# Expert weights spread by broadcast DMAs instead of matmuls, with a third gate bank

## The chip, the cores and the metric

One Trainium2 chip; the kernel runs on 8 of its cores at once, and each core works alone on one batch row, a stream of 512 tokens by 128 channels. A core has five instruction streams that run side by side and wait for each other through semaphores: TensorE (PE in the rows: matmuls, with its weight loads as PEld), VectorE (DVE), ScalarE (ACT), GpSimd (POOL) and SyncE (SP), which here only issues DMAs. TensorE writes to PSUM, eight banks of 128 partitions by 512 floats; everything else lives in SBUF. The metric is the device time in microseconds (us) of the slowest core.

## The reference

Four residual stages in a row, each on the LayerNorm of the stream:

```python
x = x + mamba_two_layers(layernorm(x))
x = x + ffn(layernorm(x))
x = x + attention(layernorm(x))
x = x + ffn(layernorm(x))

def ffn(x):                                   # 8 experts, F = 344, top 2
    logits = x @ Ws + bs
    topk_w, topk_idx = top_k(logits, 2)
    topk_w = softmax(topk_w)
    combine = sum(one_hot(topk_idx, 8) * topk_w[..., None], axis=1)
    h = silu(einsum('td,edf->tef', x, Wg)) * einsum('td,edf->tef', x, Wu)
    return einsum('ted,te->td', einsum('tef,efd->ted', h, Wd), combine)
```

Mamba is a selective scan over time (256 inner channels, 16 states). Attention is causal with ALiBi, 16 heads of 8 channels, over all 512 tokens. All is float32; the kernel reaches that on TensorE by splitting an operand into a high and a low part and adding three products.

## The kernel before

The 512 tokens are worked in two chunks of 256. The order is: Mamba in four units (two layers by two chunks) of eight state pairs each, called ("m", 0) to ("m", 3); FFN tiles 0 and 1 (the two chunks), called ("f", 0) and ("f", 1); attention in two halves of 32 steps, ("a", 0) and ("a", 1); FFN tiles 2 and 3.

Every expert is computed for every token, and the combine weight is multiplied in before the down projection. An FFN tile has 11 steps of 256 hidden channels by 256 tokens: eight steps are one expert's first 256 channels each, three "mixed" steps hold the 88 left over of all experts. The steps are counted through, g = 0 to 43. One step runs over the engines thus:

- TensorE (`pe_gate_up`): six matmuls for the gate into bank `G[g % 2]`; then the combine weights of that step's expert, one row of 256 tokens, spread over all 128 partitions by a matmul with a selector (`sel8`, L997; two matmuls with `selm` in a mixed step, L1001) into bank `CB`; then six matmuls for the up projection into `U[g % 2]`; then the six down matmuls of step g - 3 (L968 to L973).
- ScalarE: `act_silu_gate` (L1011) writes SiLU of the gate bank to the buffer `sg`; `act_hi` takes the high part of the hidden tile.
- VectorE: `dve_hidden` multiplies `sg` by the spread row (L1028, called the scaling here, semaphore `s1_done`) and then by the up bank (L1032, `prod_done`).
- GpSimd: `pool_lo` takes the low part (L1037).

The spread matmul of step g waits for the scaling of step g - 1, since there is one `CB` bank; the gate of step g waits for the SiLU of step g - 2. The combine weights themselves come from a chain that runs beside the steps of the tile before: LayerNorm (`..._moments`, `..._rstd`, `..._apply`), transpose (`pe_fx`, L857), logits, top 2 (`dve_route_a`, `act_route`, `dve_route_b`), a transpose to experts by tokens (`pe_ct`), and a copy to `cc` as a high part (`act_cc`, L943) and a low part (`dve_cc`, L948). `rstd` is three Newton steps on few values. Where a LayerNorm is marked "newton" VectorE does them, three instructions each; where it is marked "pool" GpSimd does them, four each, with the apply. The attention's second LayerNorm and that of FFN tile 2 are marked "pool".

What sets the order of the work beside the steps is a table written by hand, `PLACES`: for each engine and loop it lists at which place of the loop which step is issued. On TensorE a place p stands behind the matmuls of step p, on ScalarE behind SiLU of p and the high part of p - 1, on GpSimd behind the low part of p; on VectorE a place p stands behind the hidden pair of step p, and p - 0.5 ahead of it. Each engine runs its list in order; a step that waits holds up all behind it.

In attention, row maxima of four steps (a quad) are taken on VectorE (L1212), which frees the score banks for the next quad's scores (L1201); ScalarE takes the exponentials, TensorE transposes them (L1261) and multiplies by the values (L1296).

## Time and profile before

| | |
|---|---|
| runs of the kernel | 394.17 us median of 3 (390.1 to 397.2) |
| profiled execution | 393.91 us, span of its slowest core (core 6) 392.1 us |
| spans of the eight cores | 384.3 to 392.1 us |
| TensorE busy | 326.1 us, 83% of the span |
| VectorE busy | 289.0 us, 74% |
| ScalarE busy | 236.1 us, 60% |
| GpSimd busy | 188.0 us, 48% |
| DMA moved | 7.64 MB |

The profile is of core 6. Busy time is the union of an engine's instructions, and recorded matmuls overlap. In a row of the timeline stand the start, the duration, the engine, the source line and the operation with the tiles it writes and reads (a tile's name can be that of a buffer used again); in brackets behind it, the idle time before it and what ended that. By the timeline the scan ends near 171 us, FFN tiles 0 and 1 run to about 240, attention to 331, FFN tiles 2 and 3 to 388.5, and the output store ends the span.

### The profile page before, as it was taken

How to read it: one execution, taken by the hardware profiler on the slowest of the kernel's cores; microseconds unless marked ns; L12 is line 12 of the kernel's file. 1: busy time of each engine (PE TensorE's matmuls, PEld its weight loads, DVE VectorE, ACT ScalarE, POOL GpSimd, SP SyncE). 2: the span in 40 equal slices, each digit the busy share in tenths (PEclk: the TensorE clock that was granted, in tenths of full speed). 3: DMA queues.
4: the chain of work that ended last, by engine and by line, in shares of the span. 5: the costliest groups of instructions: out<-in, count | busy, mean ns of one | idle time of the engine just before them, and what ended most of it. 6: DMA issues, size and time to landing. Idle time of an engine off the chain costs nothing. (4 is left out here: it accounts for less than half of the span.)

```text
span 392.1 us, 6185 instructions; the slowest of 8 cores (384.3 to 392.1 us)
## 1 busy us (share of the span) xinstructions
PE 326.1 (83%) x2028; PEld 246.8 (63%) x2028; DVE 289.0 (74%) x713; ACT 236.1 (60%) x476; POOL 188.0 (48%) x185
## 2 busy tenths in 40 slices
PE   8989686988798757787999897588887887999995
PEld 6765343744565423367989795255565656899994
DVE  7779999999978999967865745344476474797662
ACT  1379865886678745414489545356577567555552
POOL 1048799449765986107379554411002200344553
PEclk9999999989898978899899996556599669999999
DMA  7300111101110110002100000000000000000000
GB/s 150 102 2 3 38 40 43 40 0 41 42 41 0 41 42 0 0 0 75 28 3 0 3 0 3 0 0 3 1 2 2 0 3 2 1 2 3 13 2 13
DMA packets 4305, 7.64 MB, mean 19 GB/s; under 512 B 425, under 2 KB 2089, under 8 KB 4274
## 3 DMA queue, kind: packets, MB, share of 16 engines
q1 hardware_dynamic: 4274, 7.25, 6.5%
q8 instruction: 16, 0.26, 0.3%
q14 instruction: 15, 0.12, 0.1%
HBM read 6.99 MB, written 0.26 MB: 18 GB/s over the span
## 5 line engine op out<-in xcount | busy, mean ns | idle before, releaser
L1037 POOL TENSOR_TENSOR hidden_lo<-hidden,hidden_hi 128x512 fp32r<-128x512 f32 x44 | 56.7, 1290 | 91.7 <-ACT hidden_hi L1016 91.6
L726 POOL TENSOR_TENSOR drive_then_state<-dtu,b_rows 128x1024 f32<-128x1024 f32 x31 | 73.2, 2364 | 43.9 <-ACT b_rows L679 42.8
L735 DVE TENSOR_TENSOR_SCAN drive_then_state<-bank,drive_then_state 128x256 f32<-128x256 f32 x128 | 82.6, 702 | 2.8 <-ACT bank L689 2.6
L689 ACT ACTIVATE bank<-dt,a_neg 128x256 f32<-128x256 f32 x128 | 54.9, 467 | 20.1 <-DVE drive_then_state L735 19.7
L667 PE MATMUL bank<-state_c,ident 128*128 128x512 f32 x128 | 65.0, 629 | 0.0
L644 PE MATMUL bank<-bc_split,row_select 128*128 128x256 f32 x128 | 39.2, 394 | 22.0 <-DVE state_c L744 20.6
L954 PE MATMUL bank<-ffn_xT_hi,ffn_w_hi 128*128 128x256 f32 x176 | 51.7, 294 | 0.0
L955 PE MATMUL bank<-ffn_xT_hi,ffn_w_lo 128*128 128x256 f32 x176 | 49.9, 284 | 0.0
L956 PE MATMUL bank<-ffn_xT_lo,ffn_w_hi 128*128 128x256 f32 x176 | 49.9, 283 | 0.0
L1016 ACT ACTIVATE hidden_hi<-hidden 128x512 fp32r<-128x512 f32 x44 | 27.8, 631 | 36.2 <-PE bank L973 34.2
L1028 DVE TENSOR_TENSOR silu_gate<-silu_gate,bank 128x512 f32<-128x512 f32 x44 | 30.2, 685 | 24.6 <-ACT silu_gate L1011 24.6
L644 PEld LDWEIGHTS bank<-bc_split,row_select 128*128 128x128 f32 x128 | 21.9, 195 | 41.8 <-DVE state_c L744 26.0
L1261 PE MATMUL bank<-ident,probs 128*128 128x128 f32 x160 | 35.1, 347 | 9.7 <-ACT probs L1218 9.5
L744 DVE TENSOR_TENSOR state_c<-drive_then_state,bank 128x1024 f32<-128x1024 f32 x32 | 38.6, 1206 | 3.3 <-PE bank L644 3.1
L1218 ACT ACTIVATE probs<-probs,neg_max 128x128 f32<-128x128 f32 (+3 forms) x64 | 34.3, 555 | 9.4 <-DVE neg_max L1212 9.1
L1212 DVE CUSTOM_DVE_ANT_0 probs<-bank,alibi 128x128 f32<-128x128 f32 (+3 forms) x64 | 29.5, 486 | 9.3 <-PE bank L1201 9.2
L1261 PEld LDWEIGHTS bank<-ident,probs 128*128 128x128 f32 x160 | 23.6, 176 | 17.2 <-ACT probs L1218 16.4
L1011 ACT ACTIVATE silu_gate<-bank 128x512 f32<-128x512 f32 x44 | 26.1, 593 | 13.5 <-PE bank L956 13.4
L954 PEld LDWEIGHTS bank<-ffn_xT_hi,ffn_w_hi 128*128 128x128 f32 x176 | 33.7, 191 | 0.5 <-issue 0.4
L955 PEld LDWEIGHTS bank<-ffn_xT_hi,ffn_w_lo 128*128 128x128 f32 x176 | 33.8, 192 | 0.2 <-issue 0.2
L956 PEld LDWEIGHTS bank<-ffn_xT_lo,ffn_w_hi 128*128 128x128 f32 x176 | 33.7, 191 | 0.0
L1032 DVE TENSOR_TENSOR hidden<-bank,silu_gate 128x512 f32<-128x512 f32 x44 | 30.5, 692 | 4.0
(233 smaller groups left out, 641.7 us busy)
## 6 DMA issues: line engine op xcount, KB each, us to landing
ffn_w_raw<-in_wffn SPq DMA_DIRECT2D x11, 384.0 KB, 3.3
w_in<-in_win SPq DMA_DIRECT2D x2, 256.0 KB, 4.2
probs<-in_wqk SPq DMA_DIRECT2D x1, 512.0 KB, 3.7
row_params<-in_rows SPq DMA_DIRECT2D x1, 396.0 KB
stream<-in_x SPq DMA_DIRECT2D x2, 128.0 KB, 3.9
w_out<-in_wout SPq DMA_DIRECT2D x1, 256.0 KB
probs<-in_rel SPq DMA_DIRECT2D x1, 256.0 KB, 3.7
out_x<-stream SPq DMA_DIRECT2D x2, 128.0 KB, 1.8
```

Of the source, the lines that this page charges most:

```text
L644: m = e.matmul(bank[:, i * C:(i + 1) * C], id2[:, n:n + 1].to_broadcast([P, P]), bc[:, k % 2, :], start=True, stop=True)
L667: m = e.matmul(Y[:], ident[:], hc[:, g % 2, i, :], start=(j == 0 and i == 0), stop=(j == PAIRS - 1 and i == 1))
L689: m = e.activation(DECAY[i][:, hh * C:(hh + 1) * C], dt[:, k % 2, hh, :], ACT.Exp, scale=aneg[:, n:n + 1])
L726: e.tensor_tensor(pair[:, :, :, 1:], over_n, over_h, ALU.mult).then_inc(drive_done, 1)
L735: m = e.tensor_tensor_scan(row[:, 1:], DECAY[i][:, hh * C:(hh + 1) * C], row[:, 1:], start, ALU.mult, ALU.add)
L744: e.tensor_tensor(hc[:, g % 2].rearrange("p n (h t) -> p n h t", h=H), pair, over_h, ALU.mult).then_inc(cmul_done, 1)
L954: e.matmul(out_, w[0], xh[:, q, :], start=start, stop=False)
L955: e.matmul(out_, w[1], xh[:, q, :], start=False, stop=False)
L956: return e.matmul(out_, w[0], xl[:, q, :], start=False, stop=stop)
L1037: e.tensor_tensor(hl[:, g % 2, :], hf[:, g % 3, :], f32(hh_[:, g % 2, :]), ALU.subtract).then_inc(lo_done, 1)
L1218: e.activation(pn[:, a % 4, 0:n], pn[:, a % 4, 0:n], ACT.Exp, bias=nm[:, a:a + 1], scale=-1.0).then_inc(aexp_done, 1)
L1261: m = e.transpose(TR[batch % 2][:, at + kb * P:at + (kb + 1) * P], pn[:, a % 4, kb * P:(kb + 1) * P], ident[:])
```

## The change

The combine weights are no longer spread by matmuls. `act_cc` copies them to SBUF as plain floats, and a new function on the DMA queue, `sp_rows`, stores them to DRAM (8 KB a tile) and reads them back broadcast over the partitions into `rows_of`, 14 rows of 256 tokens: four DMAs of two rows for the eight own steps, and 13 for the parts of the six mixed rows. The buffer `rows_of` lies over Mamba weights that are no longer used by then. Selectors, low part and bank `CB` go; the freed bank becomes a third gate bank, and the gate of step g waits for the scaling of step g - 3. SiLU is written in place to its gate bank, and the scaling reads that bank and the row in SBUF. The LayerNorm of the second attention half and of FFN tile 2 go from GpSimd to VectorE in single Newton steps. Several places in `PLACES` move with this. In the setup the second input projection of the first unit stands ahead of the first, and small constants are built elsewhere. The diff, cut to its core:

```diff
-        ("f", 0): ((-0.5, "dve_yg", 3), (0.5, "dve_post_moments", 3), (3, "dve_post", 3), (3, "dve_ffn_moments", 1),
...
+        ("f", 0): ((-0.5, "dve_yg", 3), (0.5, "dve_post_moments", 3), (2, "dve_post", 3), (3, "dve_ffn_moments", 1),
...
-        ("f", 0): ((0, "pool_post_rstd", 0), (1, "pool_post_rstd", 1), (1, "pool_post_rstd", 2), (8, "pool_att_weights"),
+        ("f", 0): ((0, "pool_post_rstd", 0), (0, "pool_post_rstd", 1), (1, "pool_post_rstd", 2), (8, "pool_att_weights"),
...
-        cc = sb("combine_split", [P, 2, C], F32R)
-        sel8, selm = sb("expert_select", [P, E_], F32R), sb("mixed_select", [P, MIXED * P], F32R)
-        sg = sb("silu_gate", [P, 2, BANK])
-        hf = sb("hidden", [P, 3, BANK])
+        combine_dram = nc.dram_tensor("combine_kept", (TILES, E_, C), F32, kind="Internal").ap()
+        ccf = sb("combine_T", [E_, 2, C])
+        rows_of = sb("combine_rows", [P, ROWS, C])
+        work = sb("gated_and_hidden", [P, 5, BANK])
+        sg, hf = work[:, 0:2, :], work[:, 2:5, :]
...
-        G, U, O, CB = (banks[0], banks[2]), (banks[1], banks[3]), banks[4], banks[5]
+        G, U, O = (banks[0], banks[2], banks[5]), (banks[1], banks[3]), banks[4]
...
-            wait(e, cb_done, FP * (t - 1))
...
-        def dve_cc(e, t):
-            b = scratch_of(("ct", t))
-            e.wait_ge(cch_done, t + 1)
-            e.tensor_tensor(cc[32:40, t % 2, :], b.bank[0:E_, 0:C], f32(cc[0:E_, t % 2, :]), ALU.subtract).then_inc(cc_done, 1)
+            wait(e, s1_done, FP * (t - 1))
+            e.activation(ccf[:, t % 2, :], b.bank[0:E_, 0:C], ACT.Copy).then_inc(cct_done, 1)
+
+        def sp_rows(e, t):
+
+            e.wait_ge(cct_done, t + 1)
+            e.dma_start(combine_dram[t], ccf[:, t % 2, :]).then_inc(rows_kept, 16)
+            e.wait_ge(rows_kept, 16 * (t + 1))
+            for r in range(0, ROWS, 2):
+                step = r + 1 if r < E_ else E_ + (r - E_) // 2
+                wait(e, s1_done, FP * (t - 1) + step + 1)
+                if r < E_:
+                    src = combine_dram[t:t + 1, r:r + 2, :].rearrange("o r t -> o (r t)").to_broadcast([P, 2 * C])
+                    e.dma_start(rows_of[:, r:r + 2, :].rearrange("p r t -> p (r t)"), src).then_inc(rows_loaded[r // 2], 16)
+                    continue
+                for n in (r, r + 1):
+                    for first, end, expert in row_parts(n):
+                        src = combine_dram[t, expert:expert + 1, :].to_broadcast([end - first, C])
+                        e.dma_start(rows_of[first:end, n, :], src).then_inc(rows_loaded[r // 2], 16)
 
...
-                e.wait_ge(cc_done, t + 1)
...
-            wait(e, silu_done, g - 1)
+            wait(e, s1_done, g - 2)
             for i in range(2):
-                m = three(e, G[g % 2][:, i * C:(i + 1) * C], pe_pair_weights("gate", p, i), t % 2)
+                m = three(e, G[g % 3][:, i * C:(i + 1) * C], pe_pair_weights("gate", p, i), t % 2)
             m.then_inc(gate_done, 1)
-            wait(e, s1_done, g)
-            if p < E_:
-                m = e.matmul(CB[:, 0:C], sel8[:, p:p + 1].to_broadcast([P, P]), cc[:, t % 2, :], start=True, stop=True)
-            else:
-                for i in range(2):
-                    at = (2 * (p - E_) + i) * P
-                    m = e.matmul(CB[:, i * C:(i + 1) * C], selm[:, at:at + P], cc[:, t % 2, :], start=True, stop=True)
-            m.then_inc(cb_done, 1)
             wait(e, prod_done, g - 1)
             for i in range(2):
...
         def act_silu_gate(e, g):
             e.wait_ge(gate_done, g + 1)
-            wait(e, prod_done, g - 1)
-            e.activation(sg[:, g % 2, :], G[g % 2][:], ACT.Silu).then_inc(silu_done, 1)
+            e.activation(G[g % 3][:], G[g % 3][:], ACT.Silu).then_inc(silu_done, 1)
...
             e.wait_ge(silu_done, g + 1)
-            e.wait_ge(cb_done, g + 1)
+            if g == FP * CH:
+                e.wait_ge(pv_done, CH * AT // G4)
+            r = p - p % 2 if p < E_ else 2 * p - E_
+            e.wait_ge(rows_loaded[r // 2], 16 * (1 if p < E_ else len(row_parts(r) + row_parts(r + 1))) * (t + 1))
             if p < E_:
-                rowsp = CB[:, 0:C].rearrange("p (o t) -> p o t", o=1).to_broadcast([P, 2, C])
+                rowsp = rows_of[:, p:p + 1, :].to_broadcast([P, 2, C])
             else:
-                rowsp = CB[:].rearrange("p (o t) -> p o t", o=2)
+                rowsp = rows_of[:, 2 * p - E_:2 * p - E_ + 2, :]
             sg2 = sg[:, g % 2, :].rearrange("p (o t) -> p o t", o=2)
-            e.tensor_tensor(sg2, sg2, rowsp, ALU.mult).then_inc(s1_done, 1)
+            e.tensor_tensor(sg2, G[g % 3][:].rearrange("p (o t) -> p o t", o=2), rowsp, ALU.mult).then_inc(s1_done, 1)
             e.wait_ge(up_done, g + 1)
...
+            sp_rows(sp, 0)
             sp.wait_ge(stream_done, SC * UNITS)
...
+            for t in range(1, TILES):
+                sp_rows(sp, t)
```

On TensorE, between the gate and the up matmuls of an own step of tile 3 (the same in every own step), before:

```order
L955 MATMUL bank<-ffn_xT_hi,ffn_w_lo 128x256
L956 MATMUL bank<-ffn_xT_lo,ffn_w_hi 128x256
L997 MATMUL bank<-combine_split,expert_select 128x256
L954 MATMUL bank<-ffn_xT_hi,ffn_w_hi 128x256
L955 MATMUL bank<-ffn_xT_hi,ffn_w_lo 128x256
```

and now:

```order
L976 MATMUL bank<-ffn_xT_hi,ffn_w_lo 128x256
L977 MATMUL bank<-ffn_xT_lo,ffn_w_hi 128x256
L975 MATMUL bank<-ffn_xT_hi,ffn_w_hi 128x256
L976 MATMUL bank<-ffn_xT_hi,ffn_w_lo 128x256
L977 MATMUL bank<-ffn_xT_lo,ffn_w_hi 128x256
```

The spread between gate (up to L956) and up is gone.

On VectorE in tile 0, from the pair of hidden step 3 on (`silu_gate`, then `hidden`), before:

```order
L1028 TENSOR_TENSOR silu_gate<-silu_gate,bank 128x512
L1032 TENSOR_TENSOR hidden<-bank,silu_gate 128x512
L799 SCALAR_TENSOR_TENSOR stream<-bank,ln_out_rstd,mamba_residual 128x128 x2
L142 BN_STATS ffn_ln_bn<-stream 128x6 x2
L145 BN_AGGR ffn_ln_mean_var<-ffn_ln_bn 128x2 x2
L153 TENSOR_SCALAR bank<-ffn_ln_mean_var 128x2
L155 TENSOR_SCALAR ffn_ln_half_var_y<-bank 128x2
L157 TENSOR_SCALAR bank<-ffn_ln_half_var_y 128x2
L200 SCALAR_TENSOR_TENSOR ffn_ln_var_y<-ffn_ln_mean_var,bank 128x2
L202 SCALAR_TENSOR_TENSOR ffn_ln_half_var_y<-ffn_ln_var_y,bank 128x2
```

and now, from the pair of step 2 to that of step 4 (both tiles are `gated_and_hidden`):

```order
L1042 TENSOR_TENSOR gated_and_hidden<-bank,combine_rows 128x512
L1046 TENSOR_TENSOR gated_and_hidden<-bank,gated_and_hidden 128x512
L814 SCALAR_TENSOR_TENSOR stream<-bank,ln_out_rstd,mamba_residual 128x128 x2
L1042 TENSOR_TENSOR gated_and_hidden<-bank,combine_rows 128x512
L1046 TENSOR_TENSOR gated_and_hidden<-bank,gated_and_hidden 128x512
L159 BN_STATS ffn_ln_bn<-stream 128x6 x2
L162 BN_AGGR ffn_ln_mean_var<-ffn_ln_bn 128x2 x2
L170 TENSOR_SCALAR bank<-ffn_ln_mean_var 128x2
L172 TENSOR_SCALAR ffn_ln_half_var_y<-bank 128x2
L174 TENSOR_SCALAR bank<-ffn_ln_half_var_y 128x2
L1042 TENSOR_TENSOR gated_and_hidden<-bank,combine_rows 128x512
L1046 TENSOR_TENSOR gated_and_hidden<-bank,gated_and_hidden 128x512
```

The residual add that waits for `ln_out_rstd` from GpSimd stood behind the pair of step 3 and now stands ahead of it; of the norm that follows, only the moments are left ahead of step 4's pair.

On VectorE in the first half of attention, at the row maxima (`neg_max`) of the second quad, before:

```order
L1212 ISA probs,neg_max<-bank,alibi 128x256
L1212 ISA neg_max 128x1
L142 BN_STATS att_ln_bn<-stream 128x6 x2
L145 BN_AGGR att_ln_mean_var<-att_ln_bn 128x2 x2
L153 TENSOR_SCALAR att_ln_guess<-att_ln_mean_var 128x2
L155 TENSOR_SCALAR att_ln_half_var_y<-att_ln_guess 128x2
L157 TENSOR_SCALAR att_ln_guess<-att_ln_half_var_y 128x2
L1212 ISA probs,neg_max<-bank,alibi 128x256
L1212 ISA neg_max 128x1
L1212 ISA probs,neg_max<-bank,alibi 128x128
L1212 ISA neg_max 128x1
L1135 TENSOR_TENSOR att_xT_lo<-bank,att_xT_hi 128x256
```

and now:

```order
L221 SCALAR_TENSOR_TENSOR att_ln_guess<-att_ln_half_var_y,att_ln_guess 128x2
L217 SCALAR_TENSOR_TENSOR att_ln_var_y<-att_ln_mean_var,att_ln_guess 128x2
L219 SCALAR_TENSOR_TENSOR att_ln_half_var_y<-att_ln_var_y,att_ln_guess 128x2
L221 SCALAR_TENSOR_TENSOR att_ln_guess<-att_ln_half_var_y,att_ln_guess 128x2
L1220 ISA probs,neg_max<-bank,alibi 128x256
L1220 ISA neg_max 128x1
L217 SCALAR_TENSOR_TENSOR att_ln_var_y<-att_ln_mean_var,att_ln_guess 128x2
L219 SCALAR_TENSOR_TENSOR att_ln_half_var_y<-att_ln_var_y,att_ln_guess 128x2
L221 SCALAR_TENSOR_TENSOR att_ln_rstd<-att_ln_half_var_y,att_ln_guess 128x2
L230 TENSOR_SCALAR ffn_normed<-stream,att_ln_mean_var,att_ln_rstd 128x128 x2
L1220 ISA probs,neg_max<-bank,alibi 128x256
L1220 ISA neg_max 128x1
```

The moments were followed by the last maximum of the quad, the norm itself being GpSimd's; now three Newton steps, with a maximum between the second and the third, and the apply to `ffn_normed` stand ahead of it.

## Rows read from the trace of the kernel before

**Rows 1.** Span and mean granted clock of two cores.
```profile
core 0: 384.3 us, clock 0.936
...
core 6: 392.1 us, clock 0.895
```

**Rows 2.** Stretches of core 6: busy us of PE, PEld, DVE, ACT, POOL; granted clock.
```profile
201.00:207.00 6.00, 5.83 (x48) 5.59 (x48) 2.88 (x5) 5.66 (x11) 6.00 (x7) 1.00 0.01 3
240.00:285.00 45.00, 35.20 (x212) 23.81 (x212) 20.05 (x95) 23.17 (x57) 8.89 (x26) 0.54 0.00 1
350.00:355.00 5.00, 4.39 (x38) 4.17 (x37) 4.75 (x13) 2.59 (x6) 2.56 (x3) 1.00 0.00 0
375.00:380.00 5.00, 5.00 (x44) 5.00 (x44) 3.18 (x6) 2.46 (x4) 2.78 (x3) 1.00 0.00 0
```

**Rows 3.** The row-spreading matmuls: ns of one (min/median/max), first and last start.
```profile
L997 PE MATMUL bank<-combine_split,expert_select x32: 280/282/414, 172.3 to 375.9; 128*128 128x256 f32 x32
...
L1001 PE MATMUL bank<-combine_split,mixed_select x24: 276/282/389, 194.8 to 382.9; 128*128 128x256 f32 x24
```

**Rows 4.** Timeline, TensorE, tile 3: start, us, engine, line, operation.
```profile
371.39 0.28 PE L997 MATMUL bank<-combine_split,expert_select 128*128 128x256 f32 x1
371.50 0.28 PE L954 MATMUL bank<-ffn_xT_hi,ffn_w_hi 128*128 128x256 f32 x1
```

**Rows 5.** VectorE: the weights' correction, first scalings of tiles 1 and 3.
```profile
166.12 0.41 DVE L948 TENSOR_TENSOR combine_split<-bank,combine_split 8x256 fp32r<-8x256 f32 x1
...
204.75 0.69 DVE L1028 TENSOR_TENSOR silu_gate<-silu_gate,bank 128x512 f32<-128x512 f32 x1 [0.86 <-ACT silu_gate L1011]
...
360.78 0.69 DVE L1028 TENSOR_TENSOR silu_gate<-silu_gate,bank 128x512 f32<-128x512 f32 x1 [0.88 <-ACT silu_gate L1011]
```

**Rows 6.** Waits of TensorE, 170 to 236: us in total, times, longest.
```profile
PE bank L997 <- DVE silu_gate L1028: 4.2, 6, 1.9
```

**Rows 7.** VectorE, tile 0, from hidden step 3 to step 6.
```profile
180.36 0.69 DVE L1032 TENSOR_TENSOR hidden<-bank,silu_gate 128x512 f32<-128x512 f32 x1
182.04 0.61 DVE L799 SCALAR_TENSOR_TENSOR stream<-bank,ln_out_rstd,mamba_residual 128x128 f32<-128x128 f32 x2 [0.99 <-POOL ln_out_rstd L196]
...
184.08 0.16 DVE L200 SCALAR_TENSOR_TENSOR ffn_ln_var_y<-ffn_ln_mean_var,bank 128x2 f32<-128x2 f32 x1
...
184.54 0.69 DVE L1028 TENSOR_TENSOR silu_gate<-silu_gate,bank 128x512 f32<-128x512 f32 x1
...
187.08 0.60 DVE L213 TENSOR_SCALAR ffn_normed<-stream,ffn_ln_mean_var,ffn_ln_rstd 128x128 f32<-128x128 f32 x2
...
190.37 0.69 DVE L1028 TENSOR_TENSOR silu_gate<-silu_gate,bank 128x512 f32<-128x512 f32 x1 [0.79 <-ACT silu_gate L1011]
```

**Rows 8.** DMA issues: KB each, us from issue to landing.
```profile
ffn_w_raw<-in_wffn SPq DMA_DIRECT2D x11, 384.0 KB, 3.3
...
out_x<-stream SPq DMA_DIRECT2D x2, 128.0 KB, 1.8
```

**Rows 9.** ScalarE: the copy of the combine weights, tiles 1 and 3.
```profile
200.32 0.36 ACT L943 ACTIVATE combine_split<-bank 8x256 fp32r<-8x256 f32 x1
...
354.74 0.37 ACT L943 ACTIVATE combine_split<-bank 8x256 fp32r<-8x256 f32 x1 [0.31 <-PE bank L936]
```

**Rows 10.** GpSimd, the LayerNorm in attention.
```profile
251.58 1.58 POOL L213 TENSOR_SCALAR ffn_normed<-stream,att_ln_mean_var,att_ln_rstd 128x128 f32<-128x128 f32 x2
```

**Rows 11.** TensorE around it.
```profile
248.19 0.81 PE L1201 MATMUL bank<-qk_parts 32*128 32x128 f32 x4
...
253.22 0.69 PE L1123 MATMUL bank<-ident,ffn_normed 128*128 128x128 f32 x2 [3.02 <-POOL ffn_normed L213]
```

**Rows 12.** VectorE: the last row maximum of the quad.
```profile
248.03 0.43 DVE L1212 CUSTOM_DVE_ANT_0 probs<-bank,alibi 128x256 f32<-128x256 f32 x1
```

**Rows 13.** TensorE at the LayerNorm of FFN tile 2.
```profile
301.72 0.44 PE L1201 MATMUL bank<-qk_parts 32*128 32x384 f32 x1 [0.72 <-DVE neg_max L1212]
...
306.20 0.45 PE L857 MATMUL bank<-ident,ffn_normed 128*128 128x128 f32 x2
```

129 lines of the change are left out of this document (65 added, 64 removed).

## Prediction

> **What bounds the kernel now.** I read the cores first: the run ends with its slowest core, core 6, at 392.1 us and a mean granted clock of 0.895, while core 0 ends at 384.3 us with 0.936 [rows 1]. So some 8 us between cores of one run hang on the clock alone, and a change worth less than that moves the time only if it moves every core. The profiled execution took 393.91 us, which is 1.8 us outside the span and 0.3 us under the median of the runs, 394.17; I sum against 393.91. Two per cent (7.9 us) is about what a measurement of this kernel can tell from no change: its three runs spread over 7.1 us.
>
> Next I read busy time by stretch on core 6 [rows 2], because the limits differ. In the last FFN tile (375 to 380) TensorE is busy 5.00 of 5 us: what it doesn't have to issue there is gained one for one. Towards the end of tile 2 (350 to 355) VectorE is busy 4.75 of 5 us, TensorE 4.39. In tile 1 (201 to 207) GpSimd is busy 6.00 of 6 and ScalarE 5.66, with alibi and weight splits for the attention placed there. In the first half of attention (240 to 285) the granted clock is 0.54, TensorE's lower level (1.2 GHz) nearly throughout, and no engine is full: chains between engines set the pace.
>
> **The change, part by part.**
>
> The row-spreading matmuls go: 32 with one and 24 for the mixed steps, 56 in all [rows 3]. One is recorded at 282 ns, but matmuls overlap: the next starts 0.11 to 0.12 us after it [rows 4], so one costs 0.118 us of issue, 14 a tile 1.65 us, all four tiles 6.6 us. In tile 3 all of it lies on the path: **-1.65 us**. Tile 2 is held by VectorE, which loses its correction of the combine weights (0.41 us [rows 5]) and nothing else; the bounds are 0 and -1.65, and I take **-0.65**, near the 0.41, since TensorE still has gaps there that the norm chain sets.
>
> Tiles 0 and 1: what the third gate bank frees. Today the spread waits until VectorE has scaled the step before, 4.2 us in six waits of the line for whole rows [rows 6]. Those waits vanish by name, but what made them is VectorE being late, and it stays late. The order below it decides. Before, the hidden pair of step 3 ends at about 181.0 and VectorE then waits 0.99 us for GpSimd's last norm step, until 182.04 [rows 7]. After, the residual add that needs that step stands before hidden step 3 instead of behind it. GpSimd's total work up to there is the same (one low-part subtraction and two norm steps change places), so the add still starts near 182.0, and step 3's pair runs 182.7 to 184.1 instead of ending at 181.0: 3.1 us late. From there the lateness is eaten by what was waited for or is now further back. The moments cost about 1.4 us, so step 4 starts near 185.5 (before 184.54); two single norm steps of 0.59 us before step 5 instead of one batch of three make it 0.5 late; the third norm step and the apply of 0.60 put step 6 at 190.8, against 190.37 [rows 7]. So VectorE leaves step 6 about 0.45 us late, and the transposes of the second chunk's normed input come about 3 us later than before, with the routing behind them. The combine weights of tile 1 are copied at the same place 9, so some 0.8 us later, and their rows must then go through DRAM. Tile 1 cannot catch up fully, since ScalarE and GpSimd are nearly full [rows 2]. I take **+0.9**, bounds -1 (VectorE was not what held step 6, and the issue time of 28 spreads, 3.3 us, comes through in part) and +2.
>
> The DRAM trip. The queue stores 8 KB, waits for it, then issues 4 pair broadcasts of 256 KB and 13 part broadcasts, in series. The nearest rows: a store of 128 KB lands 1.8 us after issue, a load of 384 KB 3.3 us [rows 8]. I take both as they stand, since no shorter ones are recorded: the first pair is there 5.1 us after the copy. The bounds are 3.4, if a store's time goes with its size (8 KB in 0.1 us), and 9, if 128 reads of one DRAM row behave worse. The Trainium skill, "DMA: Bandwidth & Descriptors", section "Anatomy of one DMA — SWDGE (gpsimd) path", speaks against the short end and against this change: a DMA has a fixed cost of about 2 us whatever its size, mostly the receipt of the write, worst when it goes to HBM. By the short end tile 1 would not wait at all, some 0.5 off the sum; by the page the sum stays as it is.
>
> Who waits for it: hidden step 0 of each tile. For tiles 0 and 2 the copy lies well ahead, two places before the scan's last pair and five steps before attention's end. In tile 1 it ends at 200.7 now [rows 9], 201.5 after; the rows are there at 206.6, and the first scaling, at 204.75 now [rows 5], waits until then, about 1.4 us. For tile 3 the copy at 354.74 [rows 9] moves one place back, about 2.3 us, less the 0.65 gained: it ends near 356.8, and the rows are there at 361.9. The first scaling of tile 3 starts at 360.78 now [rows 5], 360.1 after the gain: VectorE is 1.8 us late. TensorE does not feel it: with three gate and two up banks it can issue two steps more (4.5 us) before an up matmul needs that hidden step. So **0**, bounds 0 and +2.5 a tile; in tile 1 the same wait is inside the +0.9. Queued behind the waiting scaling on VectorE are only the next hidden steps; behind the broadcasts on the DMA queue stand the attention weights (needed after 182) and the output store, neither short of time.
>
> The first attention LayerNorm from GpSimd to VectorE. Today GpSimd works it off, ending at 253.16 with an apply of 1.58 us [rows 10], and TensorE waits 3.02 us for it [rows 11]. On VectorE it is three steps of 0.59 (184.08 to the next instruction at 184.54 shows three instructions at about 0.19) and an apply of 0.60 [rows 7], together 2.4 us. That looks like a gain of 3.0, but these now stand between the row maxima of the second quad of attention, before the last one, at 248.03 today [rows 12]. The score matmuls [rows 11] write banks which those maxima free, and the transposes in front of TensorE's wait need them: both come 2.3 us later. They ended at 250.2 (253.22 less 3.02), so 252.6 now, with the norm long done: **-0.55**, bounds -3.0 and +0.5.
>
> The FFN norm of tile 2, the same way. Here GpSimd's 5 us are hidden: the transposes at 306.20 wait for nothing [rows 13]. On VectorE the 2.4 us land between maxima for which TensorE already waits 0.72 us [rows 13]; I take a little under half, since TensorE's queue there also holds transposes and value matmuls that wait for no maximum: **+1.0**, bounds 0 and +2.4; less 0.2 for the correction of tile 2, half of 0.41.
>
> At nothing: the SiLU result stays in its bank (the scaling then reads bank and buffer instead of buffer and bank, one operand of each as now); the selectors of the setup, under TensorE's input matmuls; the two input projections that swap, both needed; the correction of tile 0 (0.41 us on VectorE, between scans), bounds -0.45 and +0.9.
>
> Sum: 0.9 - 0.55 + 0.8 - 0.65 - 1.65 = -1.15, so 393.91 - 1.15 = **392.8 us**.
>
> **The rivals.**
>
> A, the banks really decouple. For it: TensorE's waits in tiles 0 and 1 are on the scaling, 4.2 us in six on one line alone [rows 6]. Then 4.2 of waits and 3.3 of issue less 2 for the late norm give -5.5 there, the attention norm its whole -3.0, tiles 2 and 3 -2.3 with the second norm's +0.8: 393.9 - 10 = 384. Against: the full engines of [rows 2]. A half of it, 388 to 389, is as likely as the whole.
>
> B, the clock. Removing a 3 us wait in the half-clock stretch, or adding one elsewhere, may change when it rises; core 0 shows what a higher clock gives: 384.3 against 392.1 [rows 1]. If the slowest core gained half of that: 389.
>
> C, the rows come late, which ends slower. One mechanism: a trip of 9 us rather than 5.1, in tiles 1 and 3, where the copy ends only 3 to 4 us ahead of the first use [rows 5, 9]. It decides from about 8 us on, those 3 to 4 and TensorE's run-ahead of 4.5, and each us beyond counts in both tiles. At 9 us tile 3 loses 9 - 3.3 - 4.5 = 1.2; tile 1, whose run-ahead is partly used up by the late order, 3: 392.8 + 4.2 = 397. For it: all 128 partitions read the same 2 KB, which no row shows. Against: 384 KB land in 3.3 us [rows 8].
>
> D, the order in tile 0: step 3, held for 3 us, leaves TensorE idle, and its granted clock falls to the lower level. A step's 18 matmuls at 0.118 us take 2.1 us, and 4.2 there; one and a half such steps are +3: 396.
>
> E, the new third bank and rows are never late and TensorE saves nothing since VectorE is the limit everywhere but in tile 3: 394, inside my forecast.
>
> **How the numbers follow.** My forecast with E (389.5 to 396) 0.50; A 0.22, half of it below 386; B 0.08; C 0.10; D 0.10. Range: the sum's own bounds are 387 and 399 (lower ends -1 in the first tiles, -3.0, -0.2, -3.3; upper ends +2, +0.5, +2.2 and +2.5 for late rows, less 1.65); with A's upper half taken in, **385.0 to 398.5**. Faster by over 2% (below 386.3) needs nearly all of A or A with B: 0.20. Slower by over 2% (above 401.8) needs C and D together: 0.05. The rest, 0.75, is within 2%.
>
> **What would show it.** In tile 3 the steps should come 0.12 to 0.24 us closer, with TensorE still full. In tile 0 VectorE should wait some 3 us for GpSimd's norm before hidden step 3. The wait of 3.02 us on GpSimd in attention should be replaced by a wait for maxima of about 2.3. The first scaling of tiles 1 and 3 should wait 1 to 2 us for a DMA; waits of over 4 us there, with TensorE idle, would mean C. No idle TensorE in tile 0 at all would mean A. What would make the whole wrong is a granted clock that differs over attention by more than 0.1.

## The result, and the profile after

The changed kernel takes 404.3 us (median of 4 runs, 401.95 to 407.77), the kernel before 394.01 beside it: a ratio of 1.0301 [1.0226, 1.0377]. It is slower, where 392.8 us and no measurable change were forecast. The profiled execution took 401.95 us, that of before 393.91. Ratios in this document are of mean times and leave out slow executions (the cores of one die longer at a lower clock than the other's, or over 1.5% above the fastest of the kernel), so they differ a little from those of the medians, which are over all; the stage numbers of `e_alltab` and `g_old` are from such an execution.

By core, span and mean granted clock of the changed kernel; the cores that answer to [rows 1] and the slowest:

```profile
core 0: 397.2 us, clock 0.899
...
core 4: 400.2 us, clock 0.884
...
core 6: 394.9 us, clock 0.899
```

Every core is later (the mean of the eight spans goes from 387.6 to 396.0) and no core reaches the 0.936 of before. To see where, I took on each core the start of every SiLU (one a hidden step, 11 a tile: 0 to 10 are tile 0, 11 to 21 tile 1, then attention, 22 to 32 tile 2, 33 to 43 tile 3) and the median over the cores of the time between two of them. These times, in us, tell the stages apart:

| from SiLU to SiLU | before | after | difference | forecast |
|---|---|---|---|---|
| start to 0 (the scan) | 172.46 | 174.06 | +1.60 | 0 |
| 0 to 11 (tile 0) | 30.57 | 34.69 | +4.12 | } +0.9 |
| 11 to 21 (tile 1) | 30.79 | 33.32 | +2.53 | } for both |
| 21 to 22 (attention) | 94.62 | 94.58 | -0.04 | -0.55 + 1.0 - 0.2 |
| 22 to 33 (tile 2) | 26.73 | 27.75 | +1.02 | -0.65 |
| 33 to 43 (tile 3) | 22.88 | 21.63 | -1.25 | -1.65 |

The sum is +8.0, as far apart as the two profiled executions. Below, core 4 of the changed kernel, stage by stage.

**The scan's end.** Timeline of the changed kernel, ScalarE, VectorE and TensorE at the last pair (start, us, engine, line, operation; the wait before it in brackets):

```profile
164.61 0.37 ACT L952 ACTIVATE combine_T<-bank 8x256 f32<-8x256 f32 x1 [5.29 <-PE bank L945]
164.90 1.65 ACT L714 ACTIVATE bank<-dt,a_neg 128x256 f32<-128x256 f32 x4
...
165.85 2.67 DVE L750 TENSOR_TENSOR_SCAN drive_then_state<-bank,drive_then_state 128x256 f32<-128x256 f32 x4 [1.37 <-ACT bank L714]
...
169.69 0.50 PE L669 MATMUL bank<-bc_split,row_select 128*128 128x256 f32 x2 [2.94 <-DVE state_c L759]
170.03 5.29 PE L692 MATMUL bank<-state_c,ident 128*128 128x512 f32 x8
```

and of the kernel before, ScalarE and TensorE on the same core:

```profile
159.00 0.37 ACT L943 ACTIVATE combine_split<-bank 8x256 fp32r<-8x256 f32 x1 [1.18 <-PE bank L936]
...
164.90 0.50 PE L644 MATMUL bank<-bc_split,row_select 128*128 128x256 f32 x2 [2.06 <-DVE state_c L744]
165.25 3.60 PE L667 MATMUL bank<-state_c,ident 128*128 128x512 f32 x8
```

ScalarE works its queue off in order. The copy of the combine weights waits 5.29 us for its transpose, and all four decays (L714) of the last pair stand behind it; so VectorE's scan waits 1.37 us for the decays and TensorE 2.94 us for the scan. Before, only two decays stood behind the copy, it waited 1.18 us, and VectorE's scan did not wait; TensorE did, but 2.06 us. The eight matmuls behind TensorE's wait then took 5.29 us instead of 3.60. The other cores show the same: the copy waits 5.1 to 6.4 us with four decays behind it, before 1.2 or 2.9 us with two. Core 4 was the earliest core before (SiLU 0 at 169.59, where the median is 172.46).

**Tile 0.** GpSimd, VectorE and TensorE of the changed kernel, from the norm in front of hidden step 3 to the second chunk's transposes (L866) and logits (L885):

```profile
185.32 0.61 DVE L814 SCALAR_TENSOR_TENSOR stream<-bank,ln_out_rstd,mamba_residual 128x128 f32<-128x128 f32 x2 [2.55 <-POOL ln_out_rstd L213]
...
192.88 1.60 DVE L230 TENSOR_SCALAR ffn_normed<-stream,ffn_ln_mean_var,ffn_ln_rstd 128x128 f32<-128x128 f32 x2
193.14 1.26 POOL L1051 TENSOR_TENSOR hidden_lo<-gated_and_hidden,hidden_hi 128x512 fp32r<-128x512 f32 x1 [1.14 <-ACT hidden_hi L1027]
194.40 0.68 DVE L1042 TENSOR_TENSOR gated_and_hidden<-bank,combine_rows 128x512 f32<-128x512 f32 x1
...
194.53 0.69 PE L866 MATMUL bank<-ident,ffn_normed 128*128 128x128 f32 x2 [2.82 <-DVE ffn_normed L230]
195.97 1.02 PE L885 MATMUL bank<-params,ffn_xT 128*128 128x8 f32 x4 [0.75 <-ACT ffn_xT L874]
...
197.42 0.41 PE L977 MATMUL bank<-ffn_xT_lo,ffn_w_hi 128*128 128x256 f32 x1
197.63 0.41 PE L975 MATMUL bank<-ffn_xT_hi,ffn_w_hi 128*128 128x256 f32 x1
```

The same transposes on core 4 of the kernel before:

```profile
184.82 0.44 PE L857 MATMUL bank<-ident,ffn_normed 128*128 128x128 f32 x2 [0.65 <-DVE ffn_normed L213]
```

Busy us of PE, PEld, DVE, ACT, POOL in stretches of the same core, then the granted clock; the last one answers to the last of [rows 2]:

```profile
190.00:196.00 6.00, 2.41 (x15) 1.81 (x15) 5.45 (x16) 2.40 (x5) 2.55 (x2) 0.87 0.11 36
196.00:201.00 5.00, 5.00 (x23) 5.00 (x24) 2.13 (x8) 0.58 (x1) 0.00 (x0) 0.50 0.00 0
...
375.00:380.00 5.00, 5.00 (x44) 5.00 (x43) 3.81 (x7) 2.70 (x6) 3.20 (x3) 1.00 0.29 89
```

TensorE's queue is in order too: the next steps' matmuls stand behind the transposes, which wait 2.82 us, before 0.65, for a norm that was late. After that wait the clock is at its lower level (1.2 GHz, granted 0.50), and matmuls start every 0.21 us instead of the 0.12 of [rows 4]; ScalarE and GpSimd starve. The first six steps (SiLU 0 to 6) had gained 1.96 us; the next four (6 to 10) take 17.77 us instead of 11.83. In the rows the norm's apply shows an accident: its second half ends within 0.1 us of GpSimd's subtraction, at 194.4.

**The rows through DRAM.** ScalarE's copy, the queue's store and broadcasts, VectorE's first scaling and TensorE in tile 1; then the first scaling of tile 3 (these answer to [rows 5, 9]):

```profile
206.77 0.37 ACT L952 ACTIVATE combine_T<-bank 8x256 f32<-8x256 f32 x1 [0.38 <-PE bank L945]
207.17 0.29 SPq L957 DMA_DIRECT2D combine_kept<-combine_T  x1
210.14 1.84 SPq L964 DMA_DIRECT2D combine_rows<-combine_kept  x3
214.62 0.69 DVE L1042 TENSOR_TENSOR gated_and_hidden<-bank,combine_rows 128x512 f32<-128x512 f32 x1 [4.26 <-DMA combine_rows<-combine_kept]
216.15 0.38 PE L975 MATMUL bank<-ffn_xT_hi,ffn_w_hi 128*128 128x256 f32 x1 [2.28 <-DVE gated_and_hidden L1046]
...
367.15 0.27 SPq L957 DMA_DIRECT2D combine_kept<-combine_T  x1
368.46 1.77 SPq L964 DMA_DIRECT2D combine_rows<-combine_kept  x4
372.09 0.69 DVE L1042 TENSOR_TENSOR gated_and_hidden<-bank,combine_rows 128x512 f32<-128x512 f32 x1 [2.55 <-DMA combine_rows<-combine_kept]
```

From the copy's end to the scaling it is 7.5 us in tile 1 and 5.0 in tile 3 (by core, 6.3 to 8.5 in tile 1 and 4.6 to 6.4 in tile 3). In tile 1 TensorE feels it, 2.28 us. In tile 3 TensorE stays full on six cores, whose scaling starts 1.5 to 1.9 us behind the end of SiLU; on cores 0 and 7 it starts 3.2 and 3.3 us behind, TensorE waits 1.09 and 1.21 us, and the tile takes 22.96 and 23.09 us, as long as before, instead of some 21.6. On core 0:

```profile
370.67 0.39 PE L975 MATMUL bank<-ffn_xT_hi,ffn_w_hi 128*128 128x256 f32 x1 [1.09 <-DVE gated_and_hidden L1046]
```

**Attention.** TensorE's waits around the two LayerNorms that moved; ahead of them, late in tile 1, the apply of attention's first norm and the transposes that wait for it (L1131):

```profile
228.53 1.60 DVE L230 TENSOR_SCALAR ffn_normed<-stream,att_ln_mean_var,att_ln_rstd 128x128 f32<-128x128 f32 x2
...
230.18 0.44 PE L1131 MATMUL bank<-ident,ffn_normed 128*128 128x128 f32 x2 [2.82 <-DVE ffn_normed L230]
...
259.32 0.47 PE L1209 MATMUL bank<-qk_parts 32*128 32x128 f32 x1 [0.98 <-DVE neg_max L1220]
...
309.27 0.43 PE L1209 MATMUL bank<-qk_parts 32*128 32x384 f32 x1 [0.72 <-DVE neg_max L1220]
310.98 0.68 PE L1209 MATMUL bank<-qk_parts 32*128 32x384 f32 x1 [1.28 <-DVE neg_max L1220]
```

The 3.02 us of [rows 11] are 0.98 now; the 0.72 of [rows 13] is there again, with 1.28 behind it.

### The profile page after: what moved, and what is told of

It reads as the page before. It is cut to its first block and busy times, and to the rows that moved or that the text cites. A ratio compares the mean times of both kernels' runs of the same rounds, so it can differ in the third digit from the quotient of the medians.

```text
span 400.2 us, 6079 instructions; the slowest of 8 cores (391.1 to 400.2 us)
## 1 busy us (share of the span) xinstructions
PE 325.0 (81%) x1972; PEld 245.3 (61%) x1972; DVE 290.2 (73%) x721; ACT 235.6 (59%) x476; POOL 179.0 (45%) x154
## 5 line engine op out<-in xcount | busy, mean ns | idle before, releaser
L1051 POOL TENSOR_TENSOR hidden_lo<-gated_and_hidden,hidden_hi 128x512 fp32r<-128x512 f32 x44 | 56.8, 1291 | 132.6 <-ACT hidden_hi L1027 132.6
L692 PE MATMUL bank<-state_c,ident 128*128 128x512 f32 x128 | 67.0, 645 | 0.0
L714 ACT ACTIVATE bank<-dt,a_neg 128x256 f32<-128x256 f32 x128 | 54.8, 467 | 17.7 <-DVE drive_then_state L750 17.4
L669 PE MATMUL bank<-bc_split,row_select 128*128 128x256 f32 x128 | 39.6, 398 | 23.5 <-DVE state_c L759 22.1
L975 PE MATMUL bank<-ffn_xT_hi,ffn_w_hi 128*128 128x256 f32 x176 | 52.8, 300 | 4.3 <-DVE gated_and_hidden L1046 4.3
L1042 DVE TENSOR_TENSOR gated_and_hidden<-bank,combine_rows 128x512 f32<-128x512 f32 x44 | 30.3, 689 | 30.8 <-ACT bank L1022 23.8
L1027 ACT ACTIVATE hidden_hi<-gated_and_hidden 128x512 fp32r<-128x512 f32 x44 | 27.6, 628 | 35.4 <-PE bank L994 21.9
L975 PEld LDWEIGHTS bank<-ffn_xT_hi,ffn_w_hi 128*128 128x128 f32 x176 | 34.7, 197 | 5.8 <-DVE gated_and_hidden L1046 5.3
L1022 ACT ACTIVATE bank<-bank 128x512 f32<-128x512 f32 x44 | 25.6, 581 | 17.0 <-PE bank L977 16.7
L976 PEld LDWEIGHTS bank<-ffn_xT_hi,ffn_w_lo 128*128 128x128 f32 x176 | 34.8, 197 | 0.2 <-issue 0.2
L977 PEld LDWEIGHTS bank<-ffn_xT_lo,ffn_w_hi 128*128 128x128 f32 x176 | 34.6, 196 | 0.0
L692 PEld LDWEIGHTS bank<-state_c,ident 128*128 128x128 f32 x128 | 24.4, 209 | 16.2 <-issue 15.6
## 6 DMA issues: line engine op xcount, KB each, us to landing
row_params<-in_rows SPq DMA_DIRECT2D x1, 396.0 KB
```

Of the source, the lines that this page charges most:

```text
L669: m = e.matmul(bank[:, i * C:(i + 1) * C], id2[:, n:n + 1].to_broadcast([P, P]), bc[:, k % 2, :], start=True, stop=True)
L692: m = e.matmul(Y[:], ident[:], hc[:, g % 2, i, :], start=(j == 0 and i == 0), stop=(j == PAIRS - 1 and i == 1))
L714: m = e.activation(DECAY[i][:, hh * C:(hh + 1) * C], dt[:, k % 2, hh, :], ACT.Exp, scale=aneg[:, n:n + 1])
L975: e.matmul(out_, w[0], xh[:, q, :], start=start, stop=False)
L976: e.matmul(out_, w[1], xh[:, q, :], start=False, stop=False)
L977: return e.matmul(out_, w[0], xl[:, q, :], start=False, stop=stop)
```

## The experiments

My theory after the result: the order is to blame. Each engine works its queue off in order, the entries that the change moved put a step ahead of others that could run, and each idle stretch of TensorE is paid for again by the lower clock. The rivals: (R1) the rows come late through DRAM, (R2) the data path itself is slower, so that the old order would be no help, (R3) the norms on VectorE.

**Orders put back.** `e_tile0`: the changed kernel with the entries of tile 0 of before.

```diff
-        ("f", 0): ((0, "pe_out", 3), (6, "pe_fx", 1), (6, "pe_logits", 1), (9, "pe_ct", 1),),
+        ("f", 0): ((0, "pe_out", 3), (5, "pe_fx", 1), (6, "pe_logits", 1), (9, "pe_ct", 1),),
...
-                   (4, "dve_ffn_rstd", 1, 0), (4, "dve_ffn_rstd", 1, 1), (5, "dve_ffn_rstd", 1, 2), (5, "dve_ffn_apply", 1),
+                   (3.5, "dve_ffn_rstd", 1, 0), (4, "dve_ffn_rstd", 1, 1), (4.5, "dve_ffn_rstd", 1, 2), (4.5, "dve_ffn_apply", 1),
...
```

> The changed kernel with the table entries of FFN tile 0 alone put back on all engines (transposes of the normed input at place 5 and logits at 6 instead of both at 6; the residual add behind step 3 again). Theory T1, the order: in the changed kernel TensorE stands 2.8 us at the transposes and 0.75 at the logits behind them and runs the next steps at its lower clock. So SiLU 6 to SiLU 10 should fall from 17.8 us to 13 or less, SiLU 0 to 6 should give back up to 2 us of what it had won (14.5, 16.4 before), and the whole should be 3 to 5 us faster than the changed kernel, some 400 us. Theory T2, the data path (DRAM trip, rows, third bank): within 1 us of the changed kernel, SiLU 6 to 10 still above 16.

402.63 us, 1.025 [1.0172, 1.0327]. SiLU 6 to 10 is back at 12.27 us, but 4 to 6 grow from 6.66 to 10.10: the transposes, now one place earlier, wait there instead. So the first six steps give back 3.4 us (17.89 from SiLU 0 to 6), more than the 2 expected, and tile 0 gains 2.3 us net; the wait has moved, not gone. By time the run is not told apart from the changed kernel, as the intervals overlap.

`e_scan`: the changed kernel with the last scan unit's entries of before.

```diff
-                   (3.5, "act_split", 10), (5, "act_route", 0), (6, "act_cc", 0),),
+                   (3.5, "act_split", 10), (5.25, "act_route", 0), (6.25, "act_cc", 0),),
...
-                   (2.75, "dve_ffn_finish", 0), (4, "dve_fx", 0), (4.5, "dve_route_a", 0), (5.5, "dve_route_b", 0),
+                   (2.75, "dve_ffn_finish", 0), (4, "dve_fx", 0), (4.75, "dve_route_a", 0), (5.75, "dve_route_b", 0),
```

> The changed kernel with the entries of the last scan unit alone put back (copy of the combine weights at place 6.25, routing at 4.75, 5.25 and 5.75). T1: the copy at place 6 stands ahead of the decays of the next pair on ScalarE, so SiLU 0 should come 1.5 us earlier than in the changed kernel (median of the cores 172.5 instead of 174.1), and the whole 1 to 2 us. T2: SiLU 0 stays at 174, since there the rows' broadcasts run.

396.86 us, 1.011 [1.0032, 1.0188]. SiLU 0 comes at 171.59 instead of 174.06, so these quarter places (the copy, and the routing ahead of it) cost 2.5 us of the scan. The whole falls by more, some 7.5 us by the ratios and 5.5 by the mean span of the cores (see `h_scan`).

`e_alltab`: all entries of before on the new data path, the norms in attention back on GpSimd.

```diff
-                   (3.5, "act_split", 10), (5, "act_route", 0), (6, "act_cc", 0),),
...
+                   (3.5, "act_split", 10), (5.25, "act_route", 0), (6.25, "act_cc", 0),),
...
-        ("f", 2): ((1, "act_yx", 1), (6, "act_fx", 3), (8, "act_route", 3), (9, "act_cc", 3),),
+        ("f", 2): ((1, "act_yx", 1), (5, "act_fx", 3), (7, "act_route", 3), (8, "act_cc", 3),),
...
-        ffn_ln = LayerNorm("ffn_ln", sb, sem, ("act", "newton", "newton", "newton"), eps, (stats_home(6), stats_home(6), None, stats_home(6)))
+        ffn_ln = LayerNorm("ffn_ln", sb, sem, ("act", "newton", "pool", "newton"), eps, (stats_home(6), stats_home(6), None, stats_home(6)))
...
```

> The new data path alone: rows through DRAM, SiLU in place, third gate bank, but every table entry from the scan's end on as in the kernel before, and the two LayerNorms on GpSimd again. T1: the lost time was order, so 391 to 396 us: tile 3 still 1.6 us faster by its 14 matmuls, tile 1's first scaling 1 to 3 us late for the rows. T2: 401 or more, with the wait for the rows in tile 1 above 5 us.

395.24 us, 1.0082 [1.0035, 1.0128]: most of the loss is order and the place of the two norms, but not all. TensorE at the transposes of tile 0 in this kernel, and a matmul behind them:

```profile
184.87 0.62 PE L876 MATMUL bank<-ident,ffn_normed 128*128 128x128 f32 x2 [4.59 <-DVE ffn_normed L230]
...
185.93 0.41 PE L985 MATMUL bank<-ffn_xT_hi,ffn_w_hi 128*128 128x256 f32 x1
```

Freed of the spreads, TensorE comes to the transposes sooner and waits 4.59 us for the same norm, then runs at the lower level again (granted 0.70 from 186 to 190). What the data path saved ahead of a fixed place is given back at that place.

`e_oldpath`: the kernel before with the changed entries of the scan's end and of tiles 0 and 2 (its own correction of the weights stays).

```diff
-        ("f", 0): ((0, "pe_out", 3), (5, "pe_fx", 1), (6, "pe_logits", 1), (9, "pe_ct", 1),),
+        ("f", 0): ((0, "pe_out", 3), (6, "pe_fx", 1), (6, "pe_logits", 1), (9, "pe_ct", 1),),
...
-                   (3.5, "act_split", 10), (5.25, "act_route", 0), (6.25, "act_cc", 0),),
+                   (3.5, "act_split", 10), (5, "act_route", 0), (6, "act_cc", 0),),
...
```

> The kernel before (matmul spread, two gate banks) with the changed kernel's entries of the last scan unit and of tiles 0 and 2. T1: slower than the kernel before by 5 to 9 us, some 400 to 403, with TensorE standing 2 to 3 us at the transposes of the normed input in tile 0 and SiLU 6 to 10 above 15 us. T2: within 1.5 us of the kernel before.

Inconclusive as a time: its four runs spread from 394.95 to 419.77 us, too far for a ratio. In the profiled one (394.95) SiLU 0 comes at 176.12, 3.7 us late, and 6 to 10 take 13.24 us, only 1.4 more and not the 15 expected; at the transposes TensorE waits at most 0.25 us there, not 2 to 3. In this one execution the order hurts the scan in both data paths, and tile 0 mainly in the new one.

**Clock, rows, norm, banks.** `f_clock`: the changed kernel with 20 idle matmuls into a free bank, in TensorE's wait of tile 0; their result is used by nothing.

```diff
+            if t == 1:
+                s2.claim(e, ("lg", 1))
+                for _ in range(20):
+                    e.matmul(s2.bank[:, 0:C], WH[:, 0, 0:P], xh[:, 0, :], start=True, stop=True)
             e.wait_ge(ffn_ln.done, ffn_ln.all_done(t))
```

> The changed kernel with 20 dummy matmuls in TensorE's queue ahead of the transposes of tile 0, into a scratch bank that is free there: they fill most of the 2.8 us in which TensorE stands there, and change nothing else. Theory C, the lower clock after the wait is a large part of tile 0's loss: the clock stays at 1.0 from 194 to 203 us, SiLU 6 to 10 falls from 17.8 to 14 or 15, the whole by 3 to 4 us. Rival, the wait itself is the loss and the clock costs little: SiLU 6 to 10 stays above 17.

398.94 us, 1.0214 [1.0132, 1.0296]. The stretch of core 4 behind the transposes, as above:

```profile
196.00:201.00 5.00, 5.00 (x43) 5.00 (x44) 3.02 (x12) 3.14 (x7) 1.30 (x1) 1.00 0.00 0
```

The clock stays at its upper level, 43 matmuls run where there were 23, and SiLU 6 to 10 take 15.30 us by the median instead of 17.77. So it is on five cores; on cores 0, 3 and 5 the clock was 0.66 in their stretch and the stage took 16.67 us, while the changed kernel has 0.50 to 0.56 and 17.5 to 17.9 us on all eight. So 2.5 of that stage's 5.9 us excess are the clock, and the rest goes with the wait, which is as long as it was. By time the run is not told apart from the changed kernel, as the intervals overlap.

`f_stale`: tiles 1 and 3 read the rows that the tile before stored, so their tokens get other tokens' weights while the transfers stay as many and as large.

```diff
+            late = t % 2
...
+            sp_spread(e, t, t - late)
...
+        def sp_spread(e, t, kept):
...
-                    src = combine_dram[t:t + 1, r:r + 2, :].rearrange("o r t -> o (r t)").to_broadcast([P, 2 * C])
+                    src = combine_dram[kept:kept + 1, r:r + 2, :].rearrange("o r t -> o (r t)").to_broadcast([P, 2 * C])
...
```

> The changed kernel, but tiles 1 and 3 take the rows that the tile before them stored, so that the broadcasts can start before their own weights are known: the tokens of these tiles get other tokens' combine weights, the transfers are the same in number and size. Theory R, late rows cost in tile 1: no wait for a DMA in tile 1, SiLU 10 to 21 falls from 36.4 to about 33, as in the kernel before; tile 3 unchanged, since TensorE does not feel its wait; the whole 2.5 to 4 us faster. Rival, the rows' lateness is hidden by the third bank: tile 1 within 1 us.

396.76 us, 1.0132 [1.0086, 1.0178]. No scaling waits for a DMA, and SiLU 12 to 14 fall from 7.25 to 4.78 (before 5.27), but 14 to 21 stay at 24.58 (before 22.84), so tile 1 as a whole falls by 1.7. The ratio falls by more, some 6.6 us, where 2.5 to 4 were expected: the mean span of the cores falls by 4.4 us, and the slowest core stands 2.5 us above that mean where it stood 5.8. In tile 3 all eight cores take 21.6 us, cores 0 and 7 too. So R1 is a real part, small in the stages' medians and over half of the loss in the time of the slowest core.

`f_chain`: `e_alltab` with the last Mamba LayerNorm on VectorE and the FFN norm drawn ahead.

```diff
-        ("f", 0): ((-0.5, "dve_yg", 3), (0.5, "dve_post_moments", 3), (3, "dve_post", 3), (3, "dve_ffn_moments", 1),
+        ("f", 0): ((-0.5, "dve_yg", 3), (0.5, "dve_post_moments", 3), (1, "dve_post", 3), (1, "dve_ffn_moments", 1),
...
-        ("f", 0): ((0, "pool_post_rstd", 0), (1, "pool_post_rstd", 1), (1, "pool_post_rstd", 2), (8, "pool_att_weights"),
+        ("f", 0): ((8, "pool_att_weights"),
...
```

> The new data path with the old table (the run e_alltab), but the last Mamba LayerNorm, whose steps GpSimd does in tile 0, done on VectorE right behind its moments, and the norm of the second chunk behind it two places earlier. Theory N, the chain of norms ends TensorE's wait of 4.6 us in tile 0: the wait shrinks to 2 us or less, SiLU 4 to 6 from 10.1 to 8 or less, and the whole is 2 to 3 us faster than e_alltab, some 392. Rival, VectorE is full there: SiLU 0 to 6 stays at 17.9 or grows.

393.51 us, 1.0058 [1.0022, 1.0095], not told apart from `e_alltab`. The wait at the transposes is gone; a wait of 3.8 us for a hidden pair stands at step 4 instead. SiLU 0 to 10 go from 29.37 (`e_alltab`) to 28.57, but 0 to 6 stay as long (18.02 for 17.91), which is the rival's sign of a full VectorE: what 4 to 6 win (5.98 us, as the theory had it), 0 to 4 lose.

`f_twobank`: `e_alltab` with two gate banks.

```diff
-        G, U, O = (banks[0], banks[2], banks[5]), (banks[1], banks[3]), banks[4]
+        G, U, O = (banks[0], banks[2]), (banks[1], banks[3]), banks[4]
...
-            wait(e, s1_done, g - 2)
+            wait(e, s1_done, g - 1)
...
```

> The new data path with the old table (the run e_alltab), but two gate banks instead of three. Theory N: TensorE gets no less done in tile 0, since the norm chain ends its wait there (SiLU 0 to 10 within 1 us of 29.5), and the third bank shows only as cover for late rows: tile 1 1 to 2 us slower; the whole 0 to 3 us slower than e_alltab. Rival, the third bank carries the gain of tiles 2 and 3: these get slower by over 2 us.

396.75 us, 1.0092 [1.0047, 1.0137], not told apart from `e_alltab` (1.0082) by time. By medians SiLU 14 to 21 take 25.11 us instead of 24.02 and 27 to 32 take 16.72 instead of 15.95, but cores of one granted clock take the same time in both: from 27 to 32 it is 15.2 us at 1.00 and 16.7 at 0.90, and four cores are at 1.00 in `e_alltab`, two here. So what the third bank is worth is not told apart from the clock. The rival, tiles 2 and 3 slower by over 2 us, is not seen: tile 3 takes 21.61 us.

**An order that fits.** `g_best`: `f_chain` with the norm of tile 1's attention and that of tile 2 in one piece, and tile 1's combine weights one place earlier.

```diff
-        ("f", 0): ((0, "pe_out", 3), (5, "pe_fx", 1), (6, "pe_logits", 1), (9, "pe_ct", 1),),
+        ("f", 0): ((0, "pe_out", 3), (5, "pe_fx", 1), (6, "pe_logits", 1), (8, "pe_ct", 1),),
...
-                   (3, "dve_ffn_rstd", 3, 0), (3.5, "dve_ffn_rstd", 3, 1), (4, "dve_ffn_rstd", 3, 2), (4, "dve_ffn_apply", 3),
+                   (2, "dve_ffn_rstd", 3, 0), (2, "dve_ffn_rstd", 3, 1), (2, "dve_ffn_rstd", 3, 2), (2, "dve_ffn_apply", 3),
...
```

> The run f_chain with the chains that TensorE waits for drawn together: the combine weights of tile 1 transposed and copied one place earlier, the attention's first norm in tile 1 and the FFN norm in tile 2 each in one piece right behind the residual add, ahead of the next hidden pair. Theory N, these chains and the rows behind them end TensorE's waits: its waits of 3.2 to 3.5 us in tile 1 and of some 2 us in tile 2 fall below 1.5, the wait for the rows in tile 1 from 3.5 to 1.5 or less; tile 1 (SiLU 10 to 21) 2 to 3 us shorter, tile 2 1 us; the whole 388 to 390 in the mean of chips on which the kernel before takes 391, so a little under it. Rival, VectorE has no room for them in one piece: the hidden pairs come as much later, and the whole stays within 1 us of f_chain.

389.25 us (12 runs) beside 391.16: 0.9922 [0.9877, 0.9967]. It beats both kernels, the one before by little but clear of the interval. Against before by stages, it gains 1.2 us up to SiLU 0 and 1.25 in tile 3, and loses 0.9 from SiLU 0 to 11; of the 1.5 in attention nothing is sure, since the same attention code takes 93.11 us here and 94.30 in `h_scan`. In tile 2 SiLU 27 to 32 take 12.53 us instead of 13.58, but 22 to 27 take 11.91 instead of 10.80. R2 falls: on the new data path the order, and which engine does the norms, move the ratio from 1.0301 to below 1.

`g_norms`: `g_best` with the two attention-time norms on VectorE, as in the change.

```diff
-            att_ln = LayerNorm("att_ln", sba, sem, ("newton", "pool"), eps, (stats_home(6), None))
+            att_ln = LayerNorm("att_ln", sba, sem, ("newton", "newton"), eps, (stats_home(6), None))
...
```

> g_best with the two attention-time LayerNorms on VectorE in single steps, as in the change. The prediction's terms, -0.55 for the first and +1.0 for the second, would make it 0.5 us slower than g_best, which is not clear of noise; the rows should show it: the wait of 3 us on GpSimd gone, waits for row maxima in its place. Rival, the whole 3 us of the first come through: 2 us faster.

389.39 us, 0.9952 [0.991, 0.9995]; attention takes 93.07 us, `g_best` 93.11. R3 falls as a main cause; a difference of 1 us either way would not be seen here. TensorE at the first of the norms in `g_best`, where GpSimd does it:

```profile
252.06 0.69 PE L1140 MATMUL bank<-ident,ffn_normed 128*128 128x128 f32 x2 [3.04 <-POOL ffn_normed L230]
```

and in `g_norms`:

```profile
248.13 0.47 PE L1220 MATMUL bank<-qk_parts 32*128 32x128 f32 x1 [0.97 <-DVE neg_max L1231]
```

Two us less of waiting leave the stage as long as it was, as far as these two executions tell; where they go I did not settle.

`g_old`: the kernel before in the order of `g_best` for tiles 0 to 2.

```diff
-            ln_out = LayerNorm("ln_out", sbm, sem, ("act",) * (UNITS - 1) + ("pool",), eps, (stats_home(7),) * (UNITS - 1) + (None,), False)
+            ln_out = LayerNorm("ln_out", sbm, sem, ("act",) * (UNITS - 1) + ("newton",), eps, (stats_home(7),) * (UNITS - 1) + (None,), False)
...
+                   (5, "dve_fx", 1), (6, "dve_route_a", 1), (7, "dve_route_b", 1), (8.5, "dve_cc", 1),),
...
```

> The kernel before (matmul spread, two gate banks) with the same drawn-together chains as g_best. If the order is worth something by itself whatever the data path, it is 1 to 3 us faster than the kernel before. If only the new data path, whose TensorE runs ahead, waits for these chains, it is within 1 us of the kernel before, and g_best is the faster of the two by the 1.3 us of tile 3 and what tiles 0 to 2 give.

403.83 us, 1.0276 [1.0206, 1.0346], which neither branch of the expectation had. The order that puts the new data path 0.8% below the kernel before puts the old one 2.8% above it: here an order is good for one data path.

`h_scan`: `g_best` with the changed entries of the last scan unit (the reverse of `e_scan`).

```diff
-                   (3.5, "act_split", 10), (5.25, "act_route", 0), (6.25, "act_cc", 0),),
+                   (3.5, "act_split", 10), (5, "act_route", 0), (6, "act_cc", 0),),
...
```

> g_best with the changed kernel's entries of the last scan unit (copy of the combine weights at place 6, routing at 4.5, 5 and 5.5). The run e_scan took these entries away and came out 7 us faster than the changed kernel by its ratio, though SiLU 0 came only 2.5 us earlier. If the scan's order costs what SiLU 0 shows, this is 2 to 3 us slower than g_best, about the time of the kernel before. If it costs more through the clock of what follows, it is 5 us or more slower.

394.88 us, 1.0055 [1.0015, 1.0095], 1.3% or some 5 us above `g_best` by the two ratios. SiLU 0 comes at 175.67 instead of 171.26. The scan's end on core 4 of `h_scan`, ScalarE and TensorE, and the granted clock from 165 to 172:

```profile
163.71 0.38 ACT L961 ACTIVATE combine_T<-bank 8x256 f32<-8x256 f32 x1 [5.20 <-PE bank L954]
164.00 1.65 ACT L712 ACTIVATE bank<-dt,a_neg 128x256 f32<-128x256 f32 x4
...
168.79 0.71 PE L667 MATMUL bank<-bc_split,row_select 128*128 128x256 f32 x2 [2.85 <-DVE state_c L757]
...
165.00:172.00 7.00, 4.16 (x9) 1.78 (x8) 4.95 (x6) 1.93 (x3) 0.00 (x0) 0.78 0.73 179
```

and of `g_best`:

```profile
162.87 0.37 ACT L961 ACTIVATE combine_T<-bank 8x256 f32<-8x256 f32 x1 [2.87 <-PE bank L954]
163.15 0.85 ACT L712 ACTIVATE bank<-dt,a_neg 128x256 f32<-128x256 f32 x2
...
166.66 0.50 PE L667 MATMUL bank<-bc_split,row_select 128*128 128x256 f32 x2 [1.66 <-DVE state_c L757]
...
165.00:172.00 7.00, 5.34 (x25) 3.42 (x25) 3.56 (x5) 0.88 (x2) 0.00 (x0) 1.00 0.70 221
```

A quarter of a place puts the copy ahead of four decays instead of two; TensorE waits 2.85 us instead of 1.66, and only with the longer wait is the clock down (0.78 against 1.00). So it is on every core, in these 7 us: `g_best` waits 1.48 to 1.66 us and before 2.06 to 2.24, both with a clock of 1.00 on all eight; `h_scan` waits 2.85 to 2.93 with 0.78 to 0.91, and the changed kernel 2.75 to 3.16 with 0.76 to 0.92. The copy and the routing entries that go with it cost 4.4 us at SiLU 0, most of the 5 us of the whole; the second branch of the expectation, that the clock makes it 5 us or more, is about met.

## Why the prediction was wrong

Three steps failed: the sum of tiles 0 and 1 left a wait of TensorE without a price, the scan's copy was put at nothing, and TensorE's run-ahead in tile 3 was taken too large. In the order of the run:

**The scan's end (0, bounds -0.45 and +0.9; measured +1.6, and +4.4 in `h_scan`).** The failed step is "the correction of tile 0 (0.41 us on VectorE, between scans)", put at nothing. I looked at what left VectorE and not at where the copy went on ScalarE: it moved ahead of all four decays of the last pair instead of two. The prediction has "the copy lies well ahead" only as good for the rows, and no word on what stands behind it; nor is it two places ahead of the last pair, but directly ahead of that pair's decays. The order costs 2.5 us by `e_scan`; there SiLU 0 comes 0.9 us earlier than before, a gain whose cause no run shows, and the two make the +1.6.

**Tile 0 and 1 (+0.9, bounds -1 and +2; measured +6.6).** VectorE's wait of "some 3 us" for GpSimd ahead of hidden step 3 is there, 2.55 us. The sum then followed VectorE alone: step 6 was to leave it 0.45 us late. By medians over the cores its scaling of step 6 comes 18.32 us after SiLU 0 against 17.05, so 1.3 late, of which 1.0 is the apply that took 1340 to 1342 ns on all eight cores. TensorE's wait at the transposes is 2.82 or 2.83 us on every core. What failed is that the sum stopped there: "the transposes of the second chunk's normed input come about 3 us later than before" was right, by 3.2 us behind SiLU 0 on core 4, but stands in the prediction without a price, though TensorE's next steps are queued behind them. Step 8 is 3.8 us late on VectorE, step 10 4.0. This is rival D's mechanism, a wait of TensorE and then the lower clock, at the transposes instead of at step 3; I had given it 0.10 and +3.

**The DRAM trip (5.1 us, bounds 3.4 and 9).** 4.6 to 6.4 in tile 3, 6.3 to 8.5 in tile 1. Counted from SiLU's end, tile 1's scaling was to be 1.4 us late and is 2.1 to 4.3; tile 3's was to be 1.8 us late, unfelt by TensorE, and is 1.5 to 3.3, felt on the two cores with over 3. So the run-ahead of "two steps more (4.5 us)" was mis-sized: TensorE's waits of 1.09 and 1.21 us there leave it some 2.1. By `f_stale` the lateness costs 2.5 us at the start of tile 1, and more in the slowest core's time: rival C's mechanism, below its 9 us. The short end, a store whose time goes with its size, is out: 8 KB take 1.3 to 1.5 us from issue to the broadcasts in tile 3 and 2.8 to 3.3 in tile 1. The Trainium skill, "DMA: Bandwidth & Descriptors", section "Anatomy of one DMA — SWDGE (gpsimd) path", has about 2 us fixed for a transfer that GpSimd issues; the store here, issued by SyncE, lies on either side of that. The broadcasts, 3.2 to 5.5 us from issue to the scaling, are the larger part of the trip.

**Tile 1 behind the rows, and tile 2 (-0.65; measured +1.0).** In tile 1 the attention norm's steps come late, its apply takes 1.60 us, and TensorE waits 2.82 us at L1131 where before 0.65. In tile 2 SiLU 22 to 27 gain 0.9 and 27 to 32 lose 2.1, with the norm spread over places 3 to 5; in one piece (`g_best`) 27 to 32 take 12.53 us, less than the 13.58 of before, though 22 to 27 take as much more. I had taken a VectorE that "loses its correction of the combine weights (0.41 us [rows 5]) and nothing else" for the whole, with no price for waits of TensorE at the transposes and the logits; on core 4 they are 0.51 and 0.75 us, and the granted clock is 0.72 from 356 to 361.

**Attention (-0.55, +1.0 and -0.2).** The wait for maxima at the first norm was to be 2.3 us and is 0.98. At the second a new one of 1.28 us is there, near the +1.0, but on core 4 a wait of 1.37 us for GpSimd's norm went with it (core 6 of [rows 13] has none). Two terms of some 1 us were wrong against each other, and the stage did not move, which is luck; `g_norms` sees no difference either, but could not see one of 1 us. The granted clock over the stage, which would have made the whole wrong with a difference of over 0.1, differs by 0.07 at most on any core.

**Tile 3 (-1.65).** -1.25, with steps of 2.14 us for 2.25 and TensorE full: right on six cores, but a spread is worth 0.11 us a step only where it is on the path, and on cores 0 and 7, where the rows came latest, the gain was nothing.

**The rest.** The stages add up to +8.0, the ratio to some 12. The profiled execution of the changed kernel is the fastest of its four; over the runs, the mean span of the cores rises by 10.2 us (386.8 to 397.0), and the slowest core stands 5.8 us above that mean where it stood about 3.4. Part of the stages' loss is the clock. Before, it is 0.98 to 1.00 on all cores from SiLU 6 on, attention left out. Now it is 0.81 from 6 to 10 on all cores; from 14 to 21 the cores take 22.1 to 23.1 us at 1.00, 24.3 to 24.6 at 0.93 and 25.7 at 0.87 (before 22.84); from 27 to 32 they take 14.4 us at 1.00 and 15.7 at 0.89 (before 13.58). That the scan's entries return more in the whole (1.0301 to 1.011 in `e_scan`) than the 2.5 us at SiLU 0 fits a clock that follows earlier waits, but I have not shown how; with the 6.6 us of `f_stale` it is more than the whole loss, so these parts do not add up. As for the range, its lower terms add up to -7.5, so 386.4 and not 387; the time missed it at the other end.

## What to carry to other kernels

When a change makes an engine faster inside a written order, look first at the next fixed place where its in-order queue meets another engine's result: what was saved ahead of it turns into waiting there, and if the engine is TensorE the clock may fall after it and charge the wait again. Re-place the producing chain together with the change, and check every moved entry for what is queued behind it on its own engine, not only for what it feeds. A trip through DRAM with a broadcast took 4.6 to 8.5 us here and differed from core to core; it is to be used where a tile's slack covers the longest, since the time is that of the slowest core.

## What was not expected of the hardware

A VectorE instruction of 0.34 us took 1.34 us beside a GpSimd one of 1.26 us. The norm's apply in the changed kernel (ns of one, min/median/max):

```profile
L230 DVE TENSOR_SCALAR ffn_normed<-stream,ffn_ln_mean_var,ffn_ln_rstd x6: 340/346/1341, 192.9 to 355.4; 128x128 f32<-128x128 f32 x6
```

The one of 1341 ns is the second half of that at 192.88 above; it ends at 194.48 and GpSimd's subtraction at 194.40, and in the kernel before the longest took 351. The apply of attention's first norm in tile 1 (228.53 above) shows the same on seven cores, 1337 to 1343 ns. On core 0, where GpSimd's subtraction ended 0.14 us before that apply began, both halves took 0.60 us together, and TensorE waited 1.12 us at L1131, on the others 2.36 to 2.83. The Trainium skill, "SBUF — State Buffer", section "SBUF: two separate sides", calls the port pair that VectorE and GpSimd share an exclusive lock, held for a whole instruction by whichever starts first, not a shared bandwidth, when VectorE's instruction is in a two-port mode or has two inputs in SBUF. The near-equal ends and core 0 agree with it; which mode the apply ran in no row shows, and no run moved the subtraction, so this cause is argued and not shown.

The store took 2.8 to 3.3 us from issue to the broadcasts in tile 1 of the changed kernel and 1.3 to 1.5 in tile 3, with the same 8 KB, and 1.3 to 1.4 in tile 1 of `g_best`, where it is issued some 10 us earlier. The 256 KB broadcasts land after 4.4 us by the median of the page, while the 384 KB loads take 3.2:

```profile
ffn_w_raw<-in_wffn SPq DMA_DIRECT2D x11, 384.0 KB, 3.2
combine_rows<-combine_kept SPq DMA_DIRECT2D x16, 256.0 KB, 4.4
```

What the store waits for in tile 1 was not tried.
